# Eight buffers for the pieces of the matrices, other steps for gathered rows' products and for sums, another order at the end

### What is the reference?

```python
x1 = einsum('ij,bcj->bci', spiral_eye, x1).transpose(0, 2, 1)     # spiral_eye: a permutation as a 4096x4096 matrix
x2 = flip(x1, axis=1)
m1 = _mamba(_layernorm(x1), m1 weights)
m2 = _mamba(_layernorm(x2), m2 weights)
out1 = einsum('ij,bcj->bci', despiral_eye, m1.transpose(0, 2, 1))
out2 = einsum('ij,bcj->bci', despiral_r_eye, m2.transpose(0, 2, 1))
out = einsum('oc,bchw->bohw', conv_w, cat([out1, out2])) + conv_b

def _mamba(u, ...):                                               # D_IN 512, 16 states
    x, z = split(u @ in_proj)
    x = silu(conv_b + 4 taps along L)
    dt, Bs, Cs = split(x @ x_proj)
    delta = softplus(dt @ dt_w + dt_b)
    h = h * exp(delta * A) + (delta * x) * B                      # scan over the 4096 places
    y = sum over states of h * C;  y = (y + x * D) * silu(z)
    return y @ out_proj
```

### What was edited?

- The ring of pieces has 8 buffers in place of 6; before the scan 16 buffers are in use as before (8 of them lie in `hb` now, 10 before).
- Tiles 8 to 13 are searched at steps 1, 4, 7, 10, 12, 16 (before: 1, 3, 5, 7, 11, 15), and tiles 8 to 11 are turned at step 15 (before 12).
- In a unit, products "a" and "z" of gathered rows move from steps 14 and 15 to 10 and 12, "y" and "o" from 12 and 14 to 11 and 12, with their gathers and the gate.
- ScalarE takes a half's sums behind blocks 0 and 1 of steps 11 and 3 (before: blocks 2 and 3 of steps 10 and 2).
- At the end: the bias is loaded at the start, and added to `got` by GpSimd ahead of the last gathers (before: behind them); the last products go round four PSUM banks (before two).

```diff
@@ -40,9 +40,10 @@
 X_RING = 8
 PIECES = 4
 PIECE = NT // PIECES
-EYE_RING = 6
+EYE_RING = 8
 EARLY_TILES = 8
-EARLY_RING = EYE_RING + 10
+BUSY_TILES = EARLY_TILES + 4
+EARLY_RING = EYE_RING + 8
 C_LAG = 3
 SILU_AFTER = 5
 FLAG_UNIT = UNITS - 1
@@ -59,7 +60,7 @@
            (13, 0): (0, 2), (13, 1): (0, 3), (13, 2): (1, 2), (13, 3): (1, 3), (14, 0): (2, 2), (14, 1): (2, 3)}
 STEP_SIZES = {9: (0, 1), 14: (2, 3)}
 
-SUMS_AT = {(10, 2): (0, 0, 0), (10, 3): (0, 0, 1), (2, 2): (-1, 1, 0), (2, 3): (-1, 1, 1)}
+SUMS_AT = {(11, 0): (0, 0, 0), (11, 1): (0, 0, 1), (3, 0): (-1, 1, 0), (3, 1): (-1, 1, 1)}
 GATHER_UNITS = 6
 
@@ -75,8 +76,8 @@
 
 def find_steps():
 
-    at = {EARLY_TILES: 1, EARLY_TILES + 1: 3, EARLY_TILES + 2: 5, EARLY_TILES + 3: 7}
-    for i in range(EARLY_TILES + 4, NT):
+    at = {EARLY_TILES + k: step for k, step in enumerate((1, 4, 7, 10, 12, 16))}
+    for i in range(EARLY_TILES + 6, NT):
         n, slot = divmod(i - EARLY_TILES - 2, 4)
         at[i] = n * STEPS_PER_UNIT + (3, 7, 11, 15)[slot]
     for i in range(NT, NEYE):
@@ -88,10 +89,9 @@
 FIND_AT = find_steps()
 
 GATHER_LATER, MOMENTS_LATER, NORM_LATER = 2, 3, 4
-TURN_AT = {i: (i // TC - 2) * STEPS_PER_UNIT + 12 for i in range(EARLY_TILES, NT)}
-
-
-BUSY_TILES = EARLY_TILES + 4
+TURN_AT = {i: (i // TC - 2) * STEPS_PER_UNIT + (15 if i < BUSY_TILES else 12) for i in range(EARLY_TILES, NT)}
+
+
 REREAD_FROM = FIND_AT[NT - 1] + 4
 
@@ -162,10 +162,10 @@
 def after_scan_products():
     at = {}
     for e in range(NTO):
-        at.setdefault((NCH - 1 + e) * STEPS_PER_UNIT + 14, []).append(("a", e))
-        at.setdefault((NCH - 1 + e) * STEPS_PER_UNIT + 15, []).append(("z", e))
-        at.setdefault((NCH + e) * STEPS_PER_UNIT + 12, []).append(("y", e))
-        at.setdefault((NCH + e) * STEPS_PER_UNIT + 14, []).insert(0, ("o", e))
+        at.setdefault((NCH - 1 + e) * STEPS_PER_UNIT + 10, []).append(("a", e))
+        at.setdefault((NCH - 1 + e) * STEPS_PER_UNIT + 12, []).append(("z", e))
+        at.setdefault((NCH + e) * STEPS_PER_UNIT + 11, []).append(("y", e))
+        at.setdefault((NCH + e) * STEPS_PER_UNIT + 12, []).insert(0, ("o", e))
     for i in range(NTO):
         at.setdefault(LAST * STEPS_PER_UNIT + SECOND_FROM + i, []).append(("a", NTO + i))
         at.setdefault(LAST * STEPS_PER_UNIT + SECOND_FROM + i + 1, []).insert(0, ("z", NTO + i))
@@ -174,10 +174,10 @@
 
 POST_AT = after_scan_products()
 
-Z_ROWS_AT = {(NCH - 1 + e) * STEPS_PER_UNIT + 11 if e < NTO else LAST * STEPS_PER_UNIT + SECOND_FROM + e - NTO - 1: e
+Z_ROWS_AT = {(NCH - 1 + e) * STEPS_PER_UNIT + 8 if e < NTO else LAST * STEPS_PER_UNIT + SECOND_FROM + e - NTO - 1: e
              for e in range(OUTS)}
 Y_ROWS_AT = {(NCH + e) * STEPS_PER_UNIT + 8: e for e in range(NTO)}
-GATE_AT = {(NCH + e) * STEPS_PER_UNIT + 11: e for e in range(NTO)}
+GATE_AT = {(NCH + e) * STEPS_PER_UNIT + 10: e for e in range(NTO)}
 
 STORE_X_AT = {FIND_AT[i] + 8: i for i in range(EARLY_TILES, NT)}
 STORE_Y_LOW, STORE_Y_HIGH, LOAD_X = 15, 7, 12
@@ -264,6 +264,7 @@
         self.state = [c.take(DS * KI).rearrange("p (s k) -> p s k", s=DS) for _ in range(DIRS)]
         self.z_turned = c.take(KD * P).rearrange("p (k n) -> p k n", k=KD)
         self.z_first = c.take(DIN)
+        self.bias = c.take(DIM)
 
         late = c.take(NTO * DIM + 2 * DIN)
         self.got = late[:, 0:NTO * DIM].rearrange("p (i n) -> p i n", i=NTO)
@@ -295,7 +296,6 @@
         e = Carve(hb_words)
         self.last_rows = e.take(NTO * DIN).rearrange("p (i n) -> p i n", i=NTO)
         self.last_turned = e.take(NTO * DIN).rearrange("p (i k n) -> p i k n", i=NTO, k=KI)
-        self.bias = e.take(DIM)
         self.out_sb = self.x_in_words.rearrange("p (i n) -> p i n", i=NTO)
 
@@ -566,6 +566,10 @@
 
         return 2 * (i + 1) + max(0, i + 1 - NT - NTO)
 
+    def last_bank(i):
+
+        return (g_ps if i % 4 >= 2 else y_ps)[:, i % 2, 0:DIM]
+
     def from_scratch(n):
         return again or n >= NCH
 
@@ -643,6 +647,7 @@
                 load_piece(sp, j)
             for i in range(TC):
                 store_x(i)
+            sp.dma_start(lay.bias, t["bias"].to_broadcast([P, DIM])).then_inc(bias_ld, 16)
         else:
             weights.load_x(sp, t, 0)
             weights.load_projections(sp, t, 0)
@@ -688,10 +693,6 @@
             if s == LOAD_X and n + 2 < UNITS and from_scratch(n + 2):
                 load_x_in(n + 2)
         load_c(UNITS * STEPS_PER_UNIT - 1)
-        if not again:
-
-            sp.wait_ge(summed, UNITS * STEPS_PER_UNIT)
-            sp.dma_start(lay.bias, t["bias"].to_broadcast([P, DIM])).then_inc(bias_ld, 16)
         store_y(LAST, 1)
         if not again:
             for i in range(NTO):
@@ -843,6 +844,9 @@
             for b in range(BLOCKS):
                 sum_block(g, b)
         if not again:
+
+            pe.wait_ge(y_out, 2 * HALVES * UNITS)
+            pe.wait_ge(taken, len(plan.products))
             for i in range(NTO + 1):
                 if i < NTO:
 
@@ -855,13 +859,10 @@
                 if i:
                     e = i - 1
                     pe.wait_ge(last_taken, e + 1)
-                    if e >= 2:
-                        pe.wait_ge(out_ready, e - 1)
-                    else:
-
-                        pe.wait_ge(y_out, 2 * HALVES * UNITS)
+                    if e >= 4:
+                        pe.wait_ge(out_ready, e - 3)
                     for k in range(KI):
-                        m = nc.tensor.matmul(y_ps[:, e % 2, 0:DIM], lay.last_turned[:, e, k], lay.w_out[1][:, k],
+                        m = nc.tensor.matmul(last_bank(e), lay.last_turned[:, e, k], lay.w_out[1][:, k],
                                              start=(k == 0), stop=(k == KI - 1))
                     m.then_inc(last_product, 1)
 
@@ -1296,15 +1297,15 @@
         for g in range(UNITS * STEPS_PER_UNIT - C_LAG, UNITS * STEPS_PER_UNIT):
             times_c(g)
         if not again:
+            pool.wait_ge(bias_ld, 16)
+            pool.wait_ge(taken, took("o", NTO - 1))
+            nc.gpsimd.tensor_tensor(lay.got, lay.got, lay.bias.unsqueeze(1).to_broadcast([P, NTO, DIM]), ALU.add
+                                    ).then_inc(biased, 1)
             pool.wait_ge(y_st, 16 * HALVES * UNITS)
             for i in range(NTO):
                 at = NT + NTO + i
                 pool.indirect_dma_start(lay.last_rows[:, i], None, y_scr,
                                         bass.IndirectOffsetOnAxis(ap=rows[:, at:at + 1], axis=0)).then_inc(rows_got[i % X_RING], 16)
-            pool.wait_ge(bias_ld, 16)
-            pool.wait_ge(taken, took("o", NTO - 1))
-            nc.gpsimd.tensor_tensor(lay.got, lay.got, lay.bias.unsqueeze(1).to_broadcast([P, NTO, DIM]), ALU.add
-                                    ).then_inc(biased, 1)
 
     def vector_program(dve):
         def step_sizes(n, j, at):
@@ -1397,7 +1398,7 @@
             dve.wait_ge(biased, 1)
             for i in range(NTO):
                 dve.wait_ge(last_product, i + 1)
-                nc.vector.tensor_tensor(lay.out_sb[:, i], y_ps[:, i % 2, 0:DIM], lay.got[:, i], ALU.add).then_inc(out_ready, 1)
+                nc.vector.tensor_tensor(lay.out_sb[:, i], last_bank(i), lay.got[:, i], ALU.add).then_inc(out_ready, 1)
 
     return {"sync": sync_program, "tensor": tensor_program, "scalar": scalar_program, "gpsimd": gpsimd_program,
             "vector": vector_program}
```

### Where does the old version spend its time?

How to read it: one execution, slowest core, us unless ns; L and a number is a source line. 1 busy time by engine, 2 the same in 40 slices (tenths; PEclk the granted TensorE clock), 3 DMA queues, 4 the chain that set the end, 5 groups by cost and what they waited for, 6 DMA issues and landing times.

```text
span 1996.6 us, 25042 instructions; the slowest of 8 cores (1975.7 to 1996.6 us)
## 1 busy us (share of the span) xinstructions
PE 1366.6 (68%) x7554; PEld 938.9 (47%) x7554; DVE 1715.2 (86%) x1891; ACT 1447.8 (73%) x3194; POOL 1732.6 (87%) x671
## 2 busy tenths in 40 slices
PE   1766686868677786758576576867757686776665
PEld 1334555545444554435354454545444454445444
DVE  0068899999989999889898998989899998999993
ACT  3467777877868787778777786777778777786752
POOL 0078899999999999999899898899989989999993
PEclk9968896879778786978778697878868787787787
DMA  9769788998989889788888887787878888787552
GB/s 261 246 180 279 213 252 254 256 241 240 257 251 254 236 247 246 223 245 245 232 247 239 224 237 224 232 252 229 243 244 237 224 223 268 220 244 225 172 161 78
DMA packets 149888, 463.22 MB, mean 232 GB/s; under 512 B 19920, under 2 KB 41680, under 8 KB 149744
## 3 DMA queue, kind: packets, MB, share of 16 engines
q1 hardware_dynamic: 141072, 444.59, 77.4%
q0 software_dynamic: 5120, 10.52, 1.7%
q10 hardware_dynamic: 3552, 6.42, 0.9%
HBM read 434.20 MB, written 27.26 MB: 231 GB/s over the span
## 4 chain that ended last, share of the span: by engine, by line
POOL 35%; DMA 20%; issue 17%; PE 15%; DVE 7%; ACT 5%; SPq 1%; POOLq 0%; ACTq 0%; DVEq 0%
POOL arena L1267 22%; DMA arena<-bc_scr 14%; POOL arena L1198 8%; PE y_ps L809 5%; DMA arena<-despiral_dram 4%; DVE da_ps L1334 4%; PE g_ps L791 4%; POOL arena L1207 2%; DVE arena L1340 2%; PE g_ps L796 2%; DMA arena<-spiral_dram 2%; PE g_ps L761 1%; ACT da_ps L1132 1%; DVE arena L1334 1%; PE g_ps L775 1%
## 5 line engine op out<-in xcount | busy, mean ns | idle before, releaser
L1267 POOL TENSOR_TENSOR arena<-arena 128x2048 f32<-128x2048 f32 x256 | 1160.6, 4534 | 107.9 <-PE y_ps L809 73.7
L1334 DVE TENSOR_TENSOR_SCAN da_ps<-da_ps,arena 128x512 f32<-128x512 f32 x708 | 881.6, 1276 | 100.6 <-ACT da_ps L1132 85.9
L809 PE MATMUL y_ps<-arena 128*128 128x128 f32 x4096 | 597.1, 306 | 285.2 <-POOL arena L1198 284.8
L809 PEld LDWEIGHTS y_ps<-arena 128*128 128x128 f32 x4096 | 536.0, 159 | 400.8 <-POOL arena L1198 309.1
L1132 ACT ACTIVATE da_ps<-arena 128x512 f32<-128x512 f32 x1024 | 684.3, 684 | 17.5 <-ACT arena L914 0.5
L1340 DVE TENSOR_TENSOR arena<-da_ps,arena 128x512 f32<-128x512 f32 x708 | 455.2, 673 | 10.2 <-DMA arena<-bc_scr 10.2
L1334 DVE TENSOR_TENSOR_SCAN arena<-da_ps,arena 128x512 f32<-128x512 f32 x316 | 394.9, 1264 | 30.4 <-ACT da_ps L1132 30.3
L1198 POOL TENSOR_TENSOR arena<-arena 128x512 f32<-128x512 f32 (+1 forms) x256 | 390.1, 1524 | 3.1 <-ACT arena L999 3.1
L785 PE MATMUL g_ps<-arena 128*128 128x512 f32 x512 | 239.1, 612 | 4.6 <-ACT arena L924 4.5
L999 ACT ACTIVATE arena<-da_ps 128x2 f32<-128x2 f32 (+1 forms) x452 | 74.9, 166 | 190.7 <-DVE arena L1340 182.6
L976 ACT ACTIVATE arena<-arena 128x1024 f32<-128x1024 f32 x192 | 200.5, 1044 | 0.1
(11 more groups left out here) (94 smaller groups left out, 1079.7 us busy)
## 6 DMA issues: line engine op xcount, KB each, us to landing
arena<-bc_scr SPq DMA_DIRECT2D x512, 512.0 KB, 6.6
arena<-spiral_dram SPq DMA_DIRECT2D x216, 512.0 KB, 16.6
arena<-despiral_dram SPq DMA_DIRECT2D x64, 512.0 KB
y_scr<-arena SPq DMA_DIRECT2D x32, 512.0 KB
xt_scr<-arena ACTq DMA_DIRECT2D x8, 512.0 KB, 8.5
xn_scr<-arena SPq DMA_DIRECT2D x32, 128.0 KB, 9.7
arena<-xt_scr SPq DMA_DIRECT2D x8, 512.0 KB
arena<-in_proj_dram SPq DMA_DIRECT2D x2, 512.0 KB, 15.5
```

What stands on the lines that cost most here:

```text
L809: m = nc.tensor.matmul(sums_at(q, b % KH), hb[g % RING][:, b, q * P:(q + 1) * P], ident, is_transpose=True, start=False, stop=last, skip_g ...
L1267: nc.gpsimd.tensor_tensor(hb[g % RING].rearrange("p (s k) t -> p s k t", s=2), both, rows_b, ALU.mult).then_inc(bu_ready, 1)
L1334: nc.vector.tensor_tensor_scan(h, da_ps[:, b], hb[g % RING][:, b], where[:, st, k:k + 1], ALU.mult, ALU.add).then_inc(scanned, 1)
```

### How long did it take before?

| | before |
|---|---|
| time, median of 3 runs (lowest to highest) | 1996.18 us (1994.24 to 2000.38) |
| profiled execution: its own time, its span | 1998.4 us, 1996.6 us |
| cores in the profiled execution | 1975.7 to 1996.6 us |
| busy in the span: VectorE, GpSimd | 1715.2 us, 1732.6 us |
| busy in the span: ScalarE, TensorE | 1447.8 us, 1366.6 us |
| VectorE scans L1334, multiplies L1340 | 881.6 + 394.9 us, 455.2 us |
| GpSimd L1267, L1198 | 1160.6 us, 390.1 us |
| idle before GpSimd's L1267 | 107.9 us, of it 73.7 behind TensorE's L809 |
| DMA | 463.22 MB, mean 232 GB/s |

### What happened to the run time?

New time over old: 0.966, so faster.

The changed kernel takes 1926.5 us (median of 4 runs, 1924.6 to 1940.2; a fifth, outside that median, took 1931.2) beside 1996.9 us (median of 4, 1994.2 to 2000.4) before: a ratio of 0.966, with a 95% interval of 0.962 to 0.970, or 70 us less by the medians. In some executions the cores of one die have a granted clock near 0.77 where the others have 0.82, and the time is 5 to 15 us longer, as in the profiled one of the changed kernel (1940.2 us) and in two of the four runs with the products put back (1957.9 and 1960.6 us).

A forecast was written before the change was run, and what follows sets the result against it. VectorE and GpSimd were taken to bound the scan together, with only their idle time to win. Terms 15 + 5 + 3 = 23 us off, shaded to 20, gave 1976 us, range 1955 to 1998 in 8 of 10 cases.

The forecast's parts named there:

- I count nothing for it, nor for the other products moved: In the scan's units: taking the sums half a step later and moving the other products were counted as 0 us.
- TensorE's slack of about two steps: In the scan: TensorE has about two steps before GpSimd needs the buffer, so later sums and moved products count nothing.
- GpSimd's wait for the sums: In the scan: GpSimd waits 73.7 us, 22 times, for sums that stand behind TensorE's waits for pieces of the second matrices.
- The ring of buffers: Second matrices' search: two more buffers let pieces start two earlier, nearly all of TensorE's 64 us wait goes, 15 us won.
- a quarter of the 64 us of waits for pieces: Later units: only a quarter counts, 15 us, as VectorE and GpSimd near their limit and other waits take over.
- The ceiling that I set: Scan: no work is removed from VectorE or GpSimd, so only idle time can be won, some 11 us per later unit.
- The start: At the start a search holds the chain for 10 us; the change gives back perhaps half, 5 us.
- Half of the reason given: At the start: wider spacing of searches and two pieces more in hand together give back 5 us.
- The end: Last products: four banks let TensorE go on from the first gated tile, bias add no longer beside gating: 3 us less.
- the forecast's two reasons: At the end: four banks for the last products, and the bias add no longer beside the gating, together 3 us less.
- The later sums: Sums taken half a step later save ScalarE most of 36.1 us, cost TensorE more than 28.4 us; counted as nothing.
- The feared loss of 0.5 us a half: Strongest other side: later sums delay skip products in all 32 halves, losing about 0.5 us each; 2012 us; slower 0.14.

### Why was the prediction wrong?

The main cause of the 70 us: TensorE works in order and was held up twice in a unit of the second half, and each time it held up ScalarE's decays and GpSimd's buffers with it. Once, at step 7 of the units 6 to 13, it was held by a piece of the second matrices that came late, and once, at step 14 of the units 8 to 14, by a product that had to wait for VectorE's reading of its PSUM bank. With both put back (six buffers for the pieces in place of eight, and the gathered rows' products at their old steps) the kernel took 1977.8 us against 1926.5, and the units 7 to 14 took 915.7 us against 869.3 (917.8 before). These two are 51 of the 70 us; the other 19 lie mostly at the start and the end, which no run isolates.

- **"I count nothing for it, nor for the other products moved": this step failed.** The forecast was 20 us, 1976 us, with 1955 as the lower bound. The move of the gathered rows' products, counted as zero, was the largest part: with these products back alone the kernel took 1952.8 us, 26.3 more (20 to 22 by the lower pair of its runs), and with six buffers in both kernels the products are worth 34.7 us (1977.8 less 1943.1). One product carries most of it: with the out-projection "o" alone put back at step 14 it took 1945.9 us, and one step later, at 15, 1925.7. I took TensorE's slack of about two steps as a shelter for every product. It is none for a product that waits for VectorE to free its bank: TensorE then waits away its lead over VectorE, 6.2 to 7.8 us a unit on the core read, with the step's sums behind it. The hint was in the old trace: waits of TensorE at L761 (the product o), in total 45.7 us, seven times, put down to "issue".
- **The whole of GpSimd's wait for the sums was laid to the late pieces.** The forecast read its 73.7 us as the sums standing behind the searches. With six buffers alone put back that wait was 35.6 us on core 7, with the products alone 34.2 us, with both 67.3: half of it belonged to the product that was counted as nothing.
- **The ring of buffers: the sign and the wait were right, the size a little small.** I counted a quarter of the 64 us of waits for pieces, 15 us. With six buffers alone put back the kernel took 1943.1 us, 16.6 more; but with the products at their old steps the two buffers are worth 25.0 us (1977.8 less 1952.8). The quarter had no row behind it, so that it comes near 16.6 is luck. No row for these pieces is left in the waits, as forecast.
- **The ceiling that I set was sound.** I said that only VectorE's and GpSimd's idle time could be won, some 11 us in each later unit. The units 7 to 14 went from 114.7 to 108.7 us on average (917.8 and 869.3 over 8), so 6 of the 11 were won. What failed is that I let them win only what a quarter of one wait gives.
- **The start: 5 us forecast, 11 us less up to unit 1.** Half of the reason given fails: two pieces more in hand gave nothing there, as with six buffers alone put back the stretch took 235.1 us beside 235.5. What is left are the other steps of the first searches and turns, which no run puts back; with six buffers and the old products together they still gave 7 us (239.4 against 246.5).
- **The end: 3 us forecast, 8 measured** (45.7 to 37.8 us after the last scan). No run puts the old end back; the traces show the forecast's two reasons, the banks and the bias add, and don't part them. On the core read, the last products ran from 1966.9 to 1990.6 us before, with VectorE's gating and first output in between, and from 1893.5 to 1910.7 after: 23.7 against 17.2 us. That is 6.5 of the 8 us.
- **The later sums: "nothing" can't be refuted.** TensorE's wait for ScalarE's taking did grow (28.4 to 47.7 us) and ScalarE's for the sums did go (36.1 to 2.7). With the taking alone put back, from steps 11 and 3 to 10 and 2, the kernel took 1918.0 us, 8.5 less, with an interval that overlaps the changed kernel's. The feared loss of 0.5 us a half would be 16 us; half of that may be there.

The chain of waits of the changed kernel at its end, core 7 (start us, us, what), shows the products in one row behind each other:

```profile
1896.36 1.74 PE y_ps L865 x8
1898.10 0.44 PE da_ps L857 x4
1898.53 1.74 PE g_ps L865 x8
1900.27 0.44 PE da_ps L857 x4
1900.70 1.74 PE g_ps L865 x8
```

Before, the third product began at 1976.58, after 3.80 us of idle time that ended with VectorE's first output at 1976.10 to 1976.45.

### What carries over to other kernels?

An engine with slack can still set the pace: where it works in order, price a wait not by the engine's own slack but by who stands behind it in the same queue. A product that reuses a PSUM bank is best kept out of the step in which VectorE reads that bank: here it cost 19 us in that step (14) and nothing two steps before it (12) or one past it (15), though TensorE still waited 2 to 4 us a unit for the same reading at step 15. A repeated idle time put down to "issue" can be a wait whose releaser the profile doesn't show; compare its end with the ends of the readers of that bank, and look at what stands behind it, before calling it harmless.

### What did the hardware show that I had not expected?

VectorE and GpSimd got in each other's way at the old end. One gate (two inputs in SBUF) that began 0.36 us behind GpSimd's bias add took 4.73 us, where a gate alone takes 0.69 us, and ended 0.56 us behind the add. On the other seven cores the gate beside the bias add took 4.1 to 5.2 us. The timeline of before, 1969.9 to 1974.5 us:

```profile
1969.81 4.53 POOL L1306 TENSOR_TENSOR arena<-arena 128x2048 f32<-128x2048 f32 x1
...
1970.17 4.73 DVE L1395 TENSOR_TENSOR arena<-arena 128x512 f32<-128x512 f32 x1 [0.48 <-DMA arena<-y_scr,rows]
```

The Trainium skill, SBUF — State Buffer, section Who interferes with whom, says that a VectorE instruction with two SBUF inputs contends with a GpSimd instruction that reads SBUF. The trace agrees: 4.73 us where 0.69 would do, and in the changed kernel, whose bias add comes ahead of the gathers, all eight gates take 0.69 us each.

Two cores of one execution can lie further apart than the two buffers alone are worth, at the same clock: in the changed kernel's run of 1925.7 us core 1 took 1923.8 us and core 7 1906.1, with granted clocks of 0.826 and 0.827. So single cores of two kernels say little of a change of that size.
